# Masked key copies written by ScalarE from PSUM instead of by VectorE from SBUF

**Profiler page.** The page is one execution under the profiler, slowest core; times in us unless marked ns, Lnnn a source line. Parts: engine busy times, 40 slices in busy tenths (PEclk is TensorE's granted clock), DMA queues, the critical chain, the costliest instruction groups (busy, mean ns, idle before and its releaser), DMA issues.

```text
span 774.8 us, 13130 instructions
## 1 busy us (share of the span) xinstructions
PE 496.1 (64%) x3167; PEld 352.3 (45%) x3168; DVE 447.2 (58%) x1417; ACT 292.1 (38%) x1044; POOL 158.3 (20%) x182
## 2 busy tenths in 40 slices
PE   0558676668668541199899996132128666888884
PEld 0334344345445331055555653011018565778884
DVE  4466778887787745445455554445558534545441
ACT  0065676566666631034344443000013222344441
POOL 1000000405134155400000002777624000000000
PEclk9989999998999955589999998555559655999998
DMA  7961011011010000212222221111100000242333
GB/s 196 323 219 41 1 42 41 25 45 67 7 61 27 8 38 38 72 49 68 67 61 68 68 67 37 50 47 48 44 17 1 0 1 0 69 121 70 95 108 82
DMA packets 61952, 48.22 MB, mean 62 GB/s; under 512 B 7392, under 2 KB 54624, under 8 KB 61792
## 3 DMA queue, kind: packets, MB, share of 16 engines
q1 hardware_dynamic: 57824, 39.45, 17.4%
q0 software_dynamic: 4096, 8.40, 3.5%
HBM read 32.10 MB, written 15.73 MB: 62 GB/s over the span
## 4 chain that ended last, share of the span: by engine, by line
PE 40%; DVE 23%; issue 12%; POOL 10%; ACT 9%; DMA 3%; DVEq 1%; SPq 0%; POOLq 0%; ACTq 0%
PE pb L485 11%; POOL Kq L944 8%; ACT P L695 6%; PE pb L634 4%; PE pb L499 4%; DVE mx L1062 4%; PE pb L618 4%; DVE P L1072 3%; PE pb L606 2%; PE pb L492 2%; PE pb L643 2%; PE pb L364 2%; POOL sent_rows L913 2%; PE pb L580 2%; DVE xn L999 2%
## 5 line engine op out<-in xcount | busy, mean ns | idle before, releaser
L695 ACT ACTIVATE P<-pb,nm 128x128 f32<-128x128 f32 x256 | 89.8, 391 | 46.0 <-DVE nm L1065 45.4
L485 PE MATMUL pb<-W12T,xtT 128*128 x144 | 83.4, 662 | 10.3 <-DVE gl L1347 7.5
L1345 DVE TENSOR_TENSOR gl<-sig,pb 128x256 f32<-128x256 f32 x72 | 30.3, 421 | 78.0 <-ACT sig L784 78.0
L913 POOL DMA_INDIRECT sent_rows<-xr_out,slot_now x64 | 65.2, 1019 | 20.3 <-issue 20.0
L944 POOL DMA_INDIRECT Kq<-done_rows,slots_in x64 | 62.6, 978 | 21.1 <-issue 20.7
L784 ACT ACTIVATE sig<-pb 128x256 f32<-128x256 f32 x72 | 27.6, 383 | 87.2 <-PE pb L485 87.2
L695 ACT ACTIVATION_READ_ACCUMULATOR P<-pb,nm 128x1 f32 x256 | 59.1, 231 | 0.0
L1527 DVE TENSOR_TENSOR P<-Kq,pb 128x512 f32<-128x512 f32 x32 | 22.0, 687 | 47.9 <-ACT Kq L877 47.2
L499 PE MATMUL pb<-W3T,glT 128*128 x288 | 44.4, 277 | 0.1
L364 PE MATMUL pb<-ident,P 128*128 128x128 f32 x128 | 22.8, 305 | 33.7 <-DVE P L1072 33.7
L999 DVE TENSOR_SCALAR xn<-xs,mean,rstd 128x128 f32 (+1 forms) x128 | 35.6, 341 | 14.8 <-PE pb L306 12.7
(11 more groups left out here) (234 smaller groups left out, 1165.8 us busy)
## 6 DMA issues: line engine op xcount, KB each, us to landing
xt<-sent_rows SPq DMA_DIRECT2D x72, 64.0 KB, 1.8
done_rows<-yt SPq DMA_DIRECT2D x72, 64.0 KB, 1.6
ctxT<-in_ctxT SPq DMA_DIRECT2D x8, 512.0 KB, 3.7
ctx<-in_ctx SPq DMA_DIRECT2D x1, 4096.0 KB, 20.7
turned_rows<-V SPq DMA_DIRECT2D x32, 128.0 KB, 2.2
PT<-turned_rows SPq DMA_DIRECT2D x16, 256.0 KB, 3.1
mask_rows<-in_mask_rows SPq DMA_DIRECT2D x8, 256.0 KB, 3.8
W12T<-in_W12T SPq DMA_DIRECT2D x1, 2048.0 KB, 9.2
```

The costliest lines, as they stand in the source:

```text
L485: mm(flat[2 + at % 2], xtT[:, at % 2, :], W12T[:, ds(e, 1), :, :].rearrange("p a m h -> p (a m h)"), start=True, stop=True).then_inc(Z["h_ ...
L695: last = do(P[:, b % 2, h, :], pb[2 * (b % 2) + h // 4][:, h % 4, :], ACT.Exp, bias=nm[:, b % 2, h:h + 1], scale=HEAD_DIM ** -0.5, accum_o ...
L913: pool.indirect_dma_start(sent_rows, bass.IndirectOffsetOnAxis(ap=slot_now[:, k * GB + b:k * GB + b + 1], axis=0), xr_out[:, b, :], None). ...
L1345: tt(gl[:, at % 2, :], sig[:, at % 2, :], h[:, 0:H0], ALU.mult).then_inc(Z["g_pre"], 1)
```

**Timings so far.**

| | us |
|---|---|
| median of 3 runs | 780.03 (775.07 to 781.32) |
| the profiled execution, its own time | 776.64 |
| its span in the profile | 774.8 |
| busy in the span: TensorE | 496.1 (64%) |
| busy: VectorE | 447.2 (58%) |
| busy: ScalarE | 292.1 (38%) |
| the four products (L1040), 32 in all | 11.9 busy in 28 of them, 486 ns each |
| ScalarE's pass with bias (L687) | 688 ns, 8 in all |

**Reference program.**

```python
src_trans = einsum('bsf,of->bso', src, W_src) + b_src     # keys and values
tgt_trans = einsum('btf,of->bto', tgt, W_tgt) + b_tgt     # queries
...
scores = einsum('bthd,bshd->bhts', q, k) / sqrt(HEAD_DIM) # 8 heads of 16
scores = where(src_mask == 0, -inf, scores)
attn = softmax(scores)
...
x = x + L0_xattn(...)
```

**Modification.**

`kT` is gone. ScalarE writes each of the four copies straight from bank 7 as `scale * x + bias` for each partition, with a column of `head_rows` as scale and a column of a new tile `bk_rows`, the product of mask and bias, as bias. VectorE computes `bk_rows` once ahead of the groups and its four products for each group go away. TensorE's query product waits for the last of the four copies instead of for the single pass; ScalarE's list keeps the place of `keys`, and waits for the scores that last read `Kq`.

```diff
-        kT, qT = sb("kT", [D, GT]), sb("qT", [D, GT])
+        qT = sb("qT", [D, GT])
+        bk_rows = sb("bk_rows", [D, 4])
...
             def queries(g):
-                pe.wait_ge(Z["k_sb"], g + 1)
+                pe.wait_ge(Z["kq"], g + 1)
                 mm(flat[7], WqT[:], lnT[:], start=True, stop=True).then_inc(Z["q_ps"], 1)
...
             def scores(g, b):
                 if b == 0:
-                    pe.wait_ge(Z["kq"], g + 1)
                     pe.wait_ge(Z["q_sb"], g + 1)
...
             def keys(g):                                  # ScalarE
                 act.wait_ge(Z["kT_ps"], g + 1)
-                act.wait_ge(Z["kq"], g)
-                do(kT[:], flat[7], ACT.Identity, bias=bk[:]).then_inc(Z["k_sb"], 1)
+                act.wait_ge(Z["S_ps"], GB * g)
+                for i in range(4):
+                    last = do(Kq[:, :, i, :], pb[7][:, :, :], ACT.Identity, bias=bk_rows[:, i:i + 1], scale=head_rows[:, i:i + 1])
+                last.then_inc(Z["kq"], 1)
...
+            act.wait_ge(Z["bk_rows_done"], 1)
             keys(0)
...
+            ts(bk_rows[:], head_rows[:], bk[:], None, ALU.mult).then_inc(Z["bk_rows_done"], 1)
...
-            def keys(g):                                  # VectorE
-                dve.wait_ge(Z["k_sb"], g + 1)
-                for i in range(4):
-                    last = ts(Kq[:, :, i, :], kT[:].rearrange("p (b s) -> p b s", s=S), head_rows[:, i:i + 1], None, ALU.mult)
-                last.then_inc(Z["kq"], 1)
...
                 if following:
-                    keys(g + 1); queries(g + 1)
+                    queries(g + 1)
...
-            tokens(0); mask(0); keys(0); queries(0); values(0); row_max(0, 0); row_max(0, 1); divide(0, 0)
+            tokens(0); mask(0); queries(0); values(0); row_max(0, 0); row_max(0, 1); divide(0, 0)
```

More of the change, by code:

```diff
@@ L180, in build @@
             stat1 ve_done lnv rs0 nt1 nt2 nt3 rstd_done
-            xn_done lnT_ps lnT_sb lnTo_sb kT_ps k_sb kq q_ps q_sb v_ps v_sb mb S_ps mx_done nm_done exps rinv_done pn
+            xn_done lnT_ps lnT_sb lnTo_sb kT_ps kq bk_rows_done q_ps q_sb v_ps v_sb mb S_ps mx_done nm_done exps rinv_done pn
             PTa_ps PTb_ps PTa_sb PTb_sb upd_ps upd_sb out_ps xb x_upd
```

**After the run.** Change in run time: +0.56%.

The kernel after takes 781.22 us (median of 20 runs, 777.79 to 792.38), the kernel before 775.18 us in the same comparison (20 runs, 771.27 to 781.41). The ratio is 1.0056, with a 95% interval of 1.0029 to 1.0083: slower by half a per cent, some 4.3 us. (The medians lie 6.0 us apart; the ratio is not their quotient, and it leaves out two slower, disturbed runs of the kernel after.)

What follows compares the result with a forecast made beforehand. The chain of waits through the key copies and the query bias was taken to bound every hand-over. Its terms summed to -0.2 us, a further 2 us was taken off, and the forecast was 778 us, between 772 and 785.

Steps and rivals of the forecast that it cites:

- The new order of the work: At each hand-over, copies, query product and query bias come one after another; most of VectorE's 12 us saved becomes waiting.
- Four passes at 0.69 us each: ScalarE's four key copies out of PSUM at a full-clock hand-over: from 210.70 to 213.46 us, ahead of the query product.
- Five full-clock hand-overs gain 0.6 us each: At five of seven hand-overs, passes then a 1.02 us query product let the query bias start 0.6 us earlier.
- The fifth of them, into group 4: One of the five hand-overs taken as full-clock, with the query bias forecast 0.6 us earlier.
- The first group loses 1.6 us: In the first group nothing hid the copies: query product from 31.81 to 33.88, query bias 1.6 us later.
- Two low-clock hand-overs lose 0.6 us each: At two of seven hand-overs, where the key product runs at the low clock, the query bias starts 0.6 us later.
- 2 us taken off for overlapping passes and for hand-overs without routing work: Allowance on the sum: back-to-back passes may overlap at their ends, hand-overs without routing work may gain more; 2 us less.
- The rival named for the slower side: ScalarE's turned-probabilities copy queues behind four passes, about 1 us later per hand-over: 788.6 us; chance of over 1% slower 0.09.

**Why the prediction was right on the order of the work and wrong in its direction.**

The main cause: the query product, which had run beside the masked copies, was made to wait for the last of them, because both use the same PSUM bank. With the query product in a bank of its own and no such wait, the same four ScalarE copies gave a ratio to the kernel before of 0.9931 (0.9896 to 0.9966); with it, 1.0056 (1.0029 to 1.0083). The wait alone, put into the kernel before with no work moved, gave 1.0236.

In what follows a hand-over into a group is timed from the end of its key product to the start of its first row maximum, in the traces of the kernels before and after; the groups are numbered 0 to 7.

- **The new order of the work.** The prediction said that copies, query product and query bias would now run one after another, and that most of VectorE's 12 us saved would turn into waiting. That was so: VectorE's work fell by 11.4 us, and it waited 22.1 us for the query product, for which it had not waited at all. Of these, 9.8 us are in the first group, where it had waited 6.3 us for the keys before.
- **Four passes at 0.69 us each.** The sum was right, by two differences that cancel: the four took 2.78 us. One pass now takes 777 ns, with a column for the scale as well as for the bias, where the old one took 687; back to back, their ends overlap by some 0.11 us. The Trainium skill, page "ScalarE: Activation LUTs", section "What ACT_TABLE_LOAD costs", puts about 93 ns on each operand read as a column and the same on the overlap. The trace agrees: 777 less 687 is 90 ns.
- **Five full-clock hand-overs gain 0.6 us each.** This is the step that failed. It took the query product's 1.02 us from a trace in which TensorE had no gap in front of it. Into groups 2 and 3, where TensorE waited 0.60 us for the copies and the clock stayed up, the product took 1.13 and 1.12 us and the hand-overs gained 0.45 us each. Into groups 6 and 7 TensorE waited 0.88 and 0.76 us; the clock, at 1.00 of its full 2.4 GHz up to the query product, then fell to its low level of 1.2 GHz (a mean of 0.56 and 0.60 over the three microseconds from the query product on), the product took 1.74 and 1.54 us, and the hand-overs lost 0.5 us each, 7.56 us where they had taken 7.04 and 7.05.
- **The fifth of them, into group 4.** The start of its first row maximum, against the kernel before, slipped by another 2.7 us, but ahead of the hand-over: a low-clock stretch lay there, from 145 us on, that the trace before has not, and the key product took 3.78 us in place of 1.96. The hand-over itself gained 0.6 us, as forecast. One trace of each kernel can't say why the stretch lay there.
- **The first group loses 1.6 us.** Under-sized: its first row maximum came 3.2 us later, of which 0.2 is a later start of its keys. TensorE waited 2.93 us, the query product took 1.29 us, and the first scores ran at the low clock (1.73 us where 1.02 is the full-clock length). The value product did so too (3.78 us), but it had before (3.58 us). With the wait filled by unused products it took 2.05 us, and the group lost 0.4.
- **Two low-clock hand-overs lose 0.6 us each.** Under-sized: into groups 1 and 5, where the key product ran at the low clock in both kernels, they lost 0.9 and 1.0 us.
- **2 us taken off for overlapping passes and for hand-overs without routing work.** Nothing bears this term out: the four passes with their overlap took what the sum had for them, and no hand-over gained more than 0.6 us.
- **The rival named for the slower side** was ScalarE's copy of the turned probabilities queueing behind the passes. It did queue, about a microsecond at the hand-over into group 6, but it was not what held up TensorE there: the product that reads it stood behind the query product in TensorE's list. With the query in its own bank the queueing became visible as 0.41 us of waiting, in a kernel that is faster than before.

That the measured 781.22 us lie inside the stated 772 to 785 is luck: the forecast started from 780.03 us, the median of three runs of the kernel before, and over twenty runs that kernel takes 775.18. The change was forecast as 2 us faster and came out some 4.3 us slower.

So of the difference, the order of the work costs about nothing once unused products fill TensorE's wait for the copies (the ratio was then 1.0, 0.9962 to 1.0038), and what makes the kernel slower than before goes with the low clock behind TensorE's gaps. The same kind of filling took the kernel with the wait alone from 1.0236 to 1.0141. The Trainium skill, page "TensorE: Matmul & The Clock Gate", section "HAM oscillation — how this bites in real kernels", describes a kernel whose matmul bursts begin at half rate after each wait of about 3 to 5 us for data. The traces here agree in part: behind shorter waits, of about 2.4 us, six of eight query products took 1.80 to 2.08 us where 1.02 is the full-clock length, and two, behind waits of 2.36 and 2.37 us, took 1.13 and 1.12; the median length of one of the two instructions of a query product was 1061 ns with the waits unfilled and 645 with them filled.

Three cautions. The intervals with and without the filling just overlap, for the changed kernel as for the kernel with the wait alone, so the 0.56% of the clock is a rough size. The filling also sped up the first group's value product, which had been slow before the change, so it does not restore the clock of the kernel before exactly. And a mean clock over a span is not a cost: the kernel with the query in its own bank has as low a mean (0.826) as the slower one (0.827) and is the fastest; it has low-clock stretches without the wait.

**What to carry to other kernels.**

When work moves to another engine, look at what else hangs on the buffer it reads: here one shared PSUM bank turned a neighbour that had run beside the copies into one that runs behind them, and a second bank turned a loss of 0.6% into a gain of 0.7%. When a sum takes a matmul's length from a trace, ask whether the change opens a gap in front of it; if it does, price it and the products behind it at the low clock too. A cheap test for that is to fill the gap with a product nobody reads.

**What the runs showed of the hardware that was not expected.**

- A wait of TensorE of about 2.4 us in each of eight groups, in a kernel that was otherwise unchanged, cost 18 us; adding unused products of 896 columns to each of these waits made the kernel about 1% faster (ratio 1.0236, 1.0155 to 1.0316, without them and 1.0141, 1.0095 to 1.0186, with them; four runs each, so the size is rough).
- A wait as short as 0.88 us ahead of a product was followed by a fall of the clock within that product (1.74 us where 1.02 is its full-clock length), as was one of 0.76 us (1.54); behind two waits of 0.60 us at other hand-overs the clock stayed up (1.13 and 1.12 us).
- Longer waits of 1.47, 1.83 and 2.08 us in the same trace had the clock up behind them (1.12 to 1.13 us); there the key product ahead of the wait had run at the low clock (3.78, 3.78 and 3.30 us), while ahead of the waits of 0.88 and 0.76 us it had run at full clock (1.96 and 1.95 us). The length of a wait alone does not tell whether the clock is low behind it.
